# Windowed attention on eight cores: the q, k and v projections in fp32, and another numbering of v's rows

## The edit

The projections are one fp32 product each of normalised x and the fp32 weights: the fp16 halves, the operations that make them and the scale of 8 are gone, and xn has two buffers. v_sb holds its rows token first (row 8 t + s is now at its own place, where before it was at 8 s + t), so a piece is one slice s for both windows: 8 pieces of 192 KB a step, at most 3 in flight, each from 128 partitions into every eighth of 128 partitions. To match, GpSimd writes probs with its columns in that order, reading e_sb with a stride of 8 elements. Both halves of x are loaded before the pieces of a step instead of one before and one in their midst.

```diff
-PARTS = ((0, 0), (1, 0), (0, 1))
-V_FLYING = 4
+V_FLYING = 3
...
-                for piece in range(first, last):
-                    w, s = divmod(piece, SLICES)
+                for s in range(SLICES):
+                    piece = SLICES * step + s
                     turned = v_turned[piece % V_FLYING]
...
-                    to = w * L + s * UNIT_TOK
-                    sp.dma_start(v_sb[to:to + UNIT_TOK, step % 2].rearrange("p h a b d -> p h (a b d)"),
-                                 v_tok[w * L:(w + 1) * L, step % 2, s].rearrange("p a b d -> p (a b d)")).then_inc(
+                    sp.dma_start(v_sb[s:P:SLICES, step % 2].rearrange("p h a b d -> p h (a b d)"),
+                                 v_tok[:, step % 2, s].rearrange("p a b d -> p (a b d)")).then_inc(turned, 16)
...
                 if step + XBUF < STEPS:
                     sp.wait_ge(xn_made, step + 1)
                     load_x(step + XBUF, 0)
+                    load_x(step + XBUF, 1)
...
-                    turn_v(step + 1, 0, V_PIECES // 2)
-                if step + XBUF < STEPS:
-                    load_x(step + XBUF, 1)
-                if step + 1 < STEPS:
-                    turn_v(step + 1, V_PIECES // 2, V_PIECES)
+                    turn_v(step + 1)
...
-                pool.tensor_tensor(probs[:, par, :, w, :], e_sb[:, par, w], row_inv[:, par, w, :, None].broadcast_to(
-                    [P, HEADS, L]), ALU.mult).then_inc(norm_made, 1)
+                pool.tensor_tensor(probs[:, par, :, w, :].rearrange("p h (t s) -> p h t s", s=SLICES),
+                                   e_sb[:, par, w].rearrange("p h (s t) -> p h t s", s=SLICES),
+                                   row_inv[:, par, w, :, None, None].broadcast_to([P, HEADS, UNIT_TOK, SLICES]),
+                                   ALU.mult).then_inc(norm_made, 1)
...
-                wait(dve, xs_made, step)
-                nc.vector.tensor_scalar(xn[:, :], x_in[:, step % XBUF], gn_tab[:, 0:1], gn_tab[:, 1:2],
+                if step >= 2:
+                    wait_filled(dve, ("k", step - 2, LAST_PART["k"]))
+                nc.vector.tensor_scalar(xn[:, step % 2], x_in[:, step % XBUF], gn_tab[:, 0:1], gn_tab[:, 1:2],
...
-                    for i, (x_part, w_part) in enumerate(PARTS):
-                        for st, w in CORNERS:
-                            r = slice(st * C, (st + 1) * C)
-                            last = mm(banks_of(use)[st][w * DH:(w + 1) * DH, s * SET_TOK:(s + 1) * SET_TOK],
-                                      w_qkv[r, w_part, col:col + DH],
-                                      xs[r, step % 2, x_part, w * SET_TOK:(w + 1) * SET_TOK],
-                                      start=i == 0, stop=i == len(PARTS) - 1)
+                    for st, w in CORNERS:
+                        r = slice(st * C, (st + 1) * C)
+                        last = mm(banks_of(use)[st][w * DH:(w + 1) * DH, s * SET_TOK:(s + 1) * SET_TOK],
+                                  w_qkv[r, col:col + DH], xn[r, step % 2, w * SET_TOK:(w + 1) * SET_TOK],
+                                  start=True, stop=True)
```

More of the change, by code:

```diff
@@ L26 @@
 F32 = mybir.dt.float32
-F16 = mybir.dt.float16
 ALU = mybir.AluOpType
@@ L42 @@
 GN_EPS = 1e-5
-W_UP = 8.0
-SIM_UP = W_UP * W_UP * DH ** 0.5
+SIM_UP = DH ** 0.5
 TILES = 3
@@ L54 @@
 PAIRS = 4
-V_PIECES = WIN * SLICES
-V_FLYING = 4
-PARTS = ((0, 0), (1, 0), (0, 1))
+V_FLYING = 3
 CORNERS = ((0, 0), (1, 1), (0, 1), (1, 0))
@@ L129, in build @@
         avg = sb("avg", [P, P])
-        w_f = sb("w_f", [P, 3 * INNER])
-        w_qkv = sb("w_qkv", [P, 2, 3 * INNER], F16)
+        w_qkv = sb("w_qkv", [P, 3 * INNER])
         w_out = sb("w_out", [P, SLICES, C])
@@ L146, in build @@
         x_in = sb("x_in", [P, XBUF, STEP_X])
-        xn = sb("xn", [P, STEP_X])
-        xs = sb("xs", [P, 2, 2, STEP_X], F16)
+        xn = sb("xn", [P, 2, STEP_X])
         q_sb = sb("q_sb", [P, 2, SETS, TILES, HEADS, L])
@@ L192, in build @@
         xn_made = sem("xn_made")
[L193 to L196, removed]
         res_loaded = [sem(f"res_loaded{i}") for i in range(RESBUF)]
@@ L232, in wait_turned @@
         def wait_turned(eng, steps):
-            for turned in v_turned:
-                wait(eng, turned, 16 * steps * V_PIECES // V_FLYING)
+            for i, turned in enumerate(v_turned):
+                wait(eng, turned, 16 * len(range(i, SLICES * steps, V_FLYING)))
         def of_pair(slot, half):
@@ L270, in store_y, with turn_v @@
                     y_stored[step % 2], 16)
[L272 to L277, removed]
-                for piece in range(first, last):
-                    w, s = divmod(piece, SLICES)
-                    turned = v_turned[piece % V_FLYING]
-                    wait(sp, turned, 16 * ((V_PIECES * step + piece) // V_FLYING))
-                    to = w * L + s * UNIT_TOK
-                    sp.dma_start(v_sb[to:to + UNIT_TOK, step % 2].rearrange("p h a b d -> p h (a b d)"),
-                                 v_tok[w * L:(w + 1) * L, step % 2, s].rearrange("p a b d -> p (a b d)")).then_inc(
-                                     turned, 16)
+            def turn_v(step):
+                wait_read(sp, ("v", step, LAST_PART["v"]))
+                if step >= 2:
+                    wait_filled(sp, ("o", TILES * (step - 1) - 1))
+                for s in range(SLICES):
+                    piece = SLICES * step + s
+                    turned = v_turned[piece % V_FLYING]
+                    wait(sp, turned, 16 * (piece // V_FLYING))
+                    sp.dma_start(v_sb[s:P:SLICES, step % 2].rearrange("p h a b d -> p h (a b d)"),
+                                 v_tok[:, step % 2, s].rearrange("p a b d -> p (a b d)")).then_inc(turned, 16)
             for ch in range(CHUNKS):
@@ L296, in _ @@
             load_residual(1)
-            turn_v(0, 0, V_PIECES)
+            turn_v(0)
             for step in range(STEPS):
@@ L327, in _ @@
                                base=0, pattern=[[-1, P]], channel_multiplier=1).then_inc(ident_made, 1)
[L329 to L338, removed]
             def below_max(slot, w):
@@ L381, in _ @@
                 half_sums(slot + 1, 1)
-                low_part(step + 2)
                 below_max(slot + 2, 0)
@@ L391, in _ @@
                 r = slice(st * C, (st + 1) * C)
[L392 to L396, removed]
+                act.dma_start(w_qkv[r, 0:INNER], wq).then_inc(w_loaded, 16)
+                act.dma_start(w_qkv[r, INNER:3 * INNER], wkv).then_inc(w_loaded, 16)
             act.wait_ge(stat_used, CHUNKS - STAGES + 1)
@@ L411, in _ @@
             nc.scalar.activation(gn_v[:, :], gn_s[:, :], ACT.Exp)
[L413 to L419, removed]
             def read_q(use):
@@ L454, in read_v @@
                     nc.scalar.activation(v_tok[:, step % 2, :, tile, st, :],
[L455 to L459, removed]
+                                         banks_of(use)[st][:, :].rearrange("p (s d) -> p s d", d=DH),
+                                         ACT.Copy).then_inc(free_of(use), 1)
             for tile in range(2):
@@ L520, in _ @@
                 read_pt(slot - 1, 1)
-                high_part(step + 2)
                 exps(slot + 1, 0)
@@ L539, in _ @@
             for ch in range(CHUNKS):
[L540 to L543, removed]
                 dve.wait_ge(stat_loaded[ch % STAGES], 16 * (ch // STAGES + 1))
@@ L676, in keep_clock @@
                 for _ in range(products):
-                    mm(ring[1][0][:, :], w_qkv[:, 0, 0:P], w_qkv[:, 0, 0:512], start=True, stop=True)
+                    mm(ring[1][0][:, :], w_qkv[:, 0:P], w_qkv[:, 0:512], start=True, stop=True)
             pe.wait_ge(gn_step, 2)
             mm(ring[0][0][:, 0:2], avg[:, :], gn_own[:, :], start=True, stop=True).then_inc(gn_sums, 1)
-            pe.wait_ge(w_made, 1)
+            pe.wait_ge(w_loaded, 4 * 16)
             pe.wait_ge(gn_sq_made, 1)
             mm(ring[0][1][:, 0:1], avg[:, :], gn_sq[:, :], start=True, stop=True).then_inc(gn_sums, 1)
-            keep_clock(8)
+            keep_clock(2)
             pe.wait_ge(gn_made, 1)
@@ L689, in project_v @@
                 _, step, tile = use
-                for i, (x_part, w_part) in enumerate(PARTS):
-                    for st in range(SETS):
-                        r = slice(st * C, (st + 1) * C)
-                        last = mm(banks_of(use)[st][:, :],
-                                  xs[r, step % 2, x_part, SIDE + tile * P:SIDE + (tile + 1) * P],
-                                  w_qkv[r, w_part, 2 * INNER:3 * INNER], start=i == 0, stop=i == len(PARTS) - 1)
+                for st in range(SETS):
+                    r = slice(st * C, (st + 1) * C)
+                    last = mm(banks_of(use)[st][:, :], xn[r, step % 2, SIDE + tile * P:SIDE + (tile + 1) * P],
+                              w_qkv[r, 2 * INNER:3 * INNER], start=True, stop=True)
                 last.then_inc(ring_filled, 1)
@@ L716, in project @@
                 if (kind, n) == AHEAD[0]:
```

(2 more changed lines are left out.)

## What the kernel has to compute

```python
y = group_norm(x)                      # 32 groups over H, W and 2 channels
y = roll(y, (-4, -4)).reshape(windows, 64, 64)     # 64 tokens x 64 channels
q, k, v = y @ Wq, y @ Wkv[:, :512], y @ Wkv[:, 512:]   # 8 heads of 64
sim  = q @ k.T / 8 + pos_emb           # per window and head, 64 x 64
attn = softmax(sim)
out  = (attn @ v) @ Wo + bo            # heads joined, back to 64 channels
return x + roll(out, (4, 4))
```

## Baseline

| what | value |
|---|---|
| median of 3 runs | 765.16 us |
| the profiled execution | 762.39 us |
| its span, first to last instruction, slowest core | 760.6 us |
| PE, DVE, ACT, POOL busy | 527.0, 392.8, 424.7, 381.7 us |
| chain that ended last, by line | DMA v_sb 24%, DMA x_in 17%, SyncE's queue at L283 7% |
| L706 q, k projections, 4608 products | 138.9 us busy |
| L364 POOL probs, 144 operations | 147.2 us busy, 1043 ns each |
| L345 POOL e_in, 144 operations | 148.1 us busy, 1043 ns each |
| L335 POOL and L419 ACT, the halves of x | 1649 and 892 ns each |
| stretch 400 to 428 us | PE busy 18.95 of 28 us, clock 0.82, DMA share 0.58 |
| stretch 700 to 721 us | PE busy 19.82 of 21 us, clock 1.00, DMA share 0.45, 95 GB/s |

### Its profile

How to read it: one execution, slowest core, us unless ns; L and a number is a source line. 1 busy time by engine, 2 the same in 40 slices (tenths; PEclk the granted TensorE clock), 3 DMA queues, 4 the chain that set the end, 5 groups by cost and what they waited for, 6 DMA issues and landing times.

```text
span 760.6 us, 36683 instructions; the slowest of 8 cores (747.0 to 760.6 us)
## 1 busy us (share of the span) xinstructions
PE 527.0 (69%) x16380; PEld 427.1 (56%) x16380; DVE 392.8 (52%) x765; ACT 424.7 (56%) x847; POOL 381.7 (50%) x390
## 2 busy tenths in 40 slices
PE   0067296596587596668765877968859768568986
PEld 0035275476465475556554755846647647457774
DVE  3846256356355365374372644643725536437761
ACT  1056375575566565556645655646646556466753
POOL 0016174474474474455544744735546446456682
PEclk9999798998889988979978977778777799898997
DMA  9935544544545446456445554364354543544451
GB/s 258 311 91 80 92 67 93 78 85 96 76 80 102 74 80 103 56 85 105 69 76 76 80 100 70 82 91 75 79 78 78 94 82 71 105 62 76 99 81 30
DMA packets 45917, 69.73 MB, mean 92 GB/s; under 512 B 6208, under 2 KB 43072, under 8 KB 45760
## 3 DMA queue, kind: packets, MB, share of 16 engines
q1 hardware_dynamic: 44064, 66.08, 47.9%
q10 hardware_dynamic: 1696, 1.31, 0.7%
HBM read 24.90 MB, written 4.72 MB: 39 GB/s over the span
## 4 chain that ended last, share of the span: by engine, by line
DMA 45%; PE 36%; SPq 7%; DVE 5%; issue 5%; ACT 1%; POOL 0%; DVEq 0%; ACTq 0%
DMA v_sb<-v_tok 24%; DMA x_in<-x_steps 17%; PE ring L706 8%; PE ring L754 8%; PE ring L740 8%; SPq L283 7%; PE ring L773 7%; DMA k_sb<-x_ch 4%; DVE s_pos L598 4%; PE ring L693 3%; PE ring L790 1%; DVE stats L546 1%; ACT v_tok L454 0%; DVE w_qkv L542 0%; POOL xs L335 0%
## 5 line engine op out<-in xcount | busy, mean ns | idle before, releaser
L345 POOL TENSOR_TENSOR e_in<-s_pos,row_max 128x512 f32<-128x512 f32 x144 | 148.1, 1043 | 223.5 <-DVE row_max L605 220.0
L754 PE MATMUL ring<-ident,probs 128*128 128x128 f32 x576 | 98.8, 327 | 131.3 <-DVE s_pos L598 130.2
L754 PEld LDWEIGHTS ring<-ident,probs 128*128 128x128 f32 x576 | 78.2, 167 | 143.0 <-issue 136.2
L706 PE MATMUL ring<-xs,w_qkv 64*64 64x192 f16 x4608 | 138.9, 261 | 25.2 <-issue 24.5
L483 ACT ACTIVATE pt_sb<-ring 128x512 f32<-128x512 f32 x144 | 81.0, 608 | 128.7 <-PE ring L754 128.7
L364 POOL TENSOR_TENSOR probs<-e_sb,row_inv 128x512 f32<-128x512 f32 x144 | 147.2, 1043 | 0.8 <-PE ring L773 0.8
L706 PEld LDWEIGHTS ring<-xs,w_qkv 64*64 64x64 f16 x4608 | 109.2, 115 | 43.2 <-issue 41.1
L454 ACT ACTIVATE v_tok<-ring 128x512 f32<-128x512 f32 x144 | 78.1, 597 | 76.3 <-PE ring L693 65.6
L569 DVE TENSOR_SCALAR xn<-x_in,gn_tab 128x768 f32<-128x768 f32 x24 | 16.3, 679 | 185.0 <-DMA x_in<-x_steps 181.3
L740 PE MATMUL ring<-k_sb,q_sb 64*64 64x64 f32 x4608 | 100.3, 244 | 11.6 <-issue 11.2
L740 PEld LDWEIGHTS ring<-k_sb,q_sb 64*64 64x64 f32 x4608 | 93.6, 158 | 24.0 <-issue 23.8
(11 more groups left out here) (38 smaller groups left out, 319.5 us busy)
## 6 DMA issues: line engine op xcount, KB each, us to landing
v_sb<-v_tok SPq DMA_DIRECT2D x384, 96.0 KB
k_sb<-x_ch SPq DMA_DIRECT2D x18, 512.0 KB, 8.4
x_in<-x_steps SPq DMA_DIRECT2D x48, 192.0 KB, 5.6
res<-x_out SPq DMA_DIRECT2D x24, 192.0 KB, 4.7
out<-y_sb SPq DMA_DIRECT2D x24, 192.0 KB, 4.8
w_f<-wkv ACTq DMA_DIRECT2D x2, 256.0 KB, 10.0
w_f<-wq ACTq DMA_DIRECT2D x2, 128.0 KB, 8.2
pos_raw<-pos ACTq DMA_DIRECT2D x2, 128.0 KB, 7.2
```

The lines of the kernel that those rows point to most:

```text
L345: pool.tensor_tensor(e_in[:, w], s_pos[:, w], row_max[:, w, :, None].broadcast_to([P, HEADS, L]), ALU.subtract).then_inc(sub_made, 1)
L706: last = mm(banks_of(use)[st][w * DH:(w + 1) * DH, s * SET_TOK:(s + 1) * SET_TOK], w_qkv[r, w_part, col:col + DH], xs[r, step % 2, x_part, ...
L754: last = nc.tensor.transpose(banks_of(use)[half][:, h * P:(h + 1) * P], probs[:, slot % 2, half * HALF + h].rearrange("p w j -> p (w j)"), ...
```

## A guess before measuring

The prediction took the order of SyncE's queue to bound the kernel. It summed 48 us to the first scores, 20 for the first step, 23 steps of 20.5 = 472 and about 20 for the tail: 560, with overhead 564 us, range 528 to 615.

## On the chip

Faster: a run takes 25.5% less time than it did.

The changed kernel took 571.04 us (median of 4 runs, 570.12 to 573.01) against 766.72 us before (median of 4 runs taken beside it). The ratio is 0.7452, with a 95% interval of 0.7417 to 0.7487. The prediction said 564 us, within 528 to 615. The chip has a slower state that falls on some runs whatever the kernel, and ratios and intervals here use the other runs alone, so a ratio can differ slightly from that of the medians.

The account below looks back on a forecast made before the run.

Parts of the forecast that it names:

- The order of the queue bounds the kernel, and a step without the wait for x costs 20 to 21 us: SyncE's queue: x's second half behind eight pieces makes a 30.2 us loop; without that wait 20 to 21 us a step.
- The fp32 projections take 1.4 us a step less on TensorE: TensorE's q and k projections: 64 fp32 products take 3.18 us a step against 4.6 us for 192 fp16 products.
- v's projection is unchanged: TensorE's projection of v: taken to cost the same after the change as before.
- Pieces land in 7 to 9 us, 19 to 24 us a step, mostly hidden: Copies of v: eight pieces with 576 KB in flight land in 7 to 9 us each, mostly hidden by the double buffer.
- The rival: Copies of v bound by bytes: 192 KB pieces take 2 x 6.6 us, 36.8 us a step, about 930 us; slower 0.03.
- 48 us to the first scores, 20 for the first step, 20 for the tail: Parts outside the 23 steps: 48 us before the first scores, 20 for the first step, about 20 for the tail.
- The device overhead: Added on top of the 560 us sum: a little for device overhead, 4 us allowed.

## Looking back

### Why the prediction was right

The main cause of the 195.7 us is that the copy of v into v_sb no longer holds up SyncE's queue. Before, the second half of x stood behind eight slow pieces, VectorE's position adds behind x, and TensorE behind the adds. With that loop a step took 28.1 us on average, against 20.55 us after, and TensorE was busy 412 of the 562 us between 128 and 690 us. With the new pieces alone the kernel took 593.5 us (ratio 0.773), with the order of the loads alone 640.9 us (0.832), and with both 594.6 us (0.774). So either part breaks most of the loop, once the pieces are new the order of the loads adds nothing that the runs resolve, and the two gains do not add up. The fp32 projections bring the rest, 594.6 to 571.0 us, but only on top of the others: alone they made the kernel some 21 us slower.

Part of what the loop cost was clock. With the same fp16 products TensorE was busy for 527.0 us before, at a mean granted clock of 0.859, and for 473.4 us with the new pieces and order, at 0.988. Per step, between 100 and 540 us, idle time fell from 7.5 to 2.6 us and busy time from 20.5 to 18.8 us. The fp32 projections then brought busy time back to 20.4 us and idle time down to 0.2 us.

Point by point:

- "The order of the queue bounds the kernel, and a step without the wait for x costs 20 to 21 us": right in the step, and in the wait, which is gone. The means is only half right: the slow pieces were as much a part of the loop as the order, and with the order alone a step still took 23.2 us. The step was read from a stretch near the end of the kernel before where no x is loaded and TensorE is busy, 20.8 us a step. The kernel after has 20.55 us a step over its whole length. 23 steps of that are 472.7 us, where the prediction had 472.
- "The fp32 projections take 1.4 us a step less on TensorE": wrong, in sign. The shorter time came from counting the records of the output products as products. That group has 64 records for 32 products, as each of these fp32 products leaves two records. A step's 64 fp32 products for q and k therefore leave 128 records and take 5.9 us (the sum of that line in one step of the chain after), against 4.6 us for the 192 fp16 products.
- "v's projection is unchanged": wrong. It takes 1.06 us a tile instead of 0.76 us. Together with q and k that is 2.2 us of work more a step by these rows, not 1.4 us less; all of TensorE's busy time rose by 1.5 us a step.
- What saved the step's time is a term the prediction did not have. In the fp16 kernel with the same pieces and order TensorE was idle for 53 of the 440 us between 100 and 540 us, and the profile names no releaser for it. The long gaps, 43 a core, all end 1.0 to 1.7 us after a 16 KB packet of instructions landed, all lie on a grid of 129 weight loads in the program, and fall mostly inside runs of products, where no semaphore is waited for. The kernel after was idle for 4 us, with 8 such gaps. That the packets cause the gaps is argued from these records; no run changed them alone. A step of it was 21.4 us against 20.55 us, 20 us over 23 steps, and its first output came 5 us later. By this account the gain of fp32 is in fewer and longer instructions, not in shorter products. Leaving out the making of the halves gave 590.1 us, no resolved gain.
- "Pieces land in 7 to 9 us, 19 to 24 us a step, mostly hidden": hidden they were, but they land in 3.3 us (median) and a step's eight are issued in 7.9 us. The old latency was carried over to the new rows, while the rows written were what made it long: at the old piece size, in spread rows, the packets took 261 us of the DMA engines instead of 364 us before. The rival, pieces of double size in double the time and 36.8 us a step, rested on that latency too and did not come. Its round of 13.8 us is also 0.6 us more than the 2 x 6.6 = 13.2 us beside it, with no reason given.
- "48 us to the first scores, 20 for the first step, 20 for the tail": the parts outside the 23 steps came to 97.2 us (89.1 us to the first output, 8.1 us from the start of the last one to the end) where the prediction had 88. The first scores alone started at 56.7 us, 9 us late. They had started at 56.9 us in the kernel before too, where 48.2 us is the start of TensorE's first projection, so the 48 us was a wrong reading of the old trace and no effect of the change. The span of 569.9 us is thus 9.9 us above the predicted sum of 560. The device overhead was 1.8 us in that execution (571.69 us), where 4 us had been allowed.

The total was close because the step length was taken from a stretch of the old kernel in which the wait was already absent. The closeness is in part luck. The fp16 kernel with the new pieces and order took 21.4 us a step on average, not the 20.8 us of that stretch. The prediction then took only 0.3 of its 1.4 us for fp32 off (20.5 us), and two errors under that term nearly cancelled: its sign (1.5 us more work) and the idle time it did not know of (2.4 us less), together 0.9 us less a step.

The Trainium skill, SBUF — State Buffer, section Door 1, has the DMA side of SBUF in 16 ports, each serving groups of 4 neighbouring partitions. By its map, eight neighbouring rows reach 2 ports, rows 8 apart over 64 partitions reach 4, and over 128 partitions 8. The traces agree in their order: 18 to 21, 13.5 to 14.8 and 7.9 us to issue a step of v. The last pair also differs in piece size, in the number in flight and in the partitions read, so no run here isolates the ports.

### What to carry to other kernels

Look in the old trace for a stretch in which the wait you remove is already absent, and take the step length from there; it counts effects that a sum of terms misses, but it is one stretch, and the average here was 0.6 us a step longer. Count fp32 products in the program and not by their records, of which one product can leave two. In a queue that runs in order, count what stands ahead of the transfer that the busiest engine waits for, and note that making those transfers fast and moving them away can be worth the same gain, once. When TensorE's gaps fall inside a group of products with no semaphore in it, count its instructions against the packets of the instruction queue: fewer, longer products can win over shorter ones.

### What the runs showed of the hardware

- Instructions came in packets of 16 KB, one for 127 product records of TensorE, never under 3.2 us apart in any of the eight kernels. Where 129 records take 3.6 us of TensorE's work, against a median of 3.9 us between packets, TensorE was idle for 53 of 440 us; where they take 4.3 us, for 4 us.
- The data queue's 44064 packets, with 57% of their bytes in the copies of v from SBUF to SBUF, cost 364 us of DMA engine time when each piece went to 8 neighbouring partitions, 261 us at rows 8 apart, and 235 us when a piece also spanned all 128 partitions.
- GpSimd's product of the probabilities went from 1043 to 1329 ns when one operand was read with a step of 8 fp32 elements, 27% more. The Trainium skill, GPSIMD Engine Reference, section Performance pitfalls for Q7 kernels, states some 50% more per element for such kernels at a read step above 8 bytes. The trace shows the direction and a smaller size, for a product that also has one more dimension than before. It cost little here: GpSimd is 67% busy, and this product is 2% of the chain that ended last, most of it in the first step and the tail.
- With waits gone, the granted clock stayed near its upper level, 2.4 GHz (0.990 on the slowest core, against 0.859). Before, after 8.29 us of idle time, eight transposes took 1.94 us; in the kernel after, in the step shown at the top, they take 1.09 us. The line of the kernel before, in the timeline of PE, 416 to 424 us:

```profile
416.58 1.94 PE L754 MATMUL ring<-ident,probs 128*128 128x128 f32 x8 [8.29 <-DVE s_pos L598]
```
